# Moving the wait for the next rows behind other TensorE work, and reordering the first attention

### Which function is being tuned?

```python
# first attention (layer 0)
q, k, v = split_heads(x @ Wq + bq), split_heads(x @ Wk + bk), split_heads(x @ Wv + bv)
scores = einsum('bhqd,bhkd->bhqk', q, k) / sqrt(32) + beta * adj
scores = where(adj > 0, scores, -9e15)
out = einsum('bhqk,bhkd->bhqd', softmax(scores), v)
x = layernorm(x + out)
...
# second attention (layer 2), bias = adj + adj
q, k, v = x @ Wq.T, x @ Wk.T, x @ Wv.T + bv
scores = einsum('bqhd,bkhd->bhqk', q, k) * 384 ** -0.5 + bias
p = softmax(where(any(scores != 0), scores, -inf))
out = einsum('bhqk,bkhd->bqhd', p, v) @ Wo.T + bo
x = layernorm(x + out)
```

### Which lines change?

Four things are altered in the streams of TensorE and ScalarE. In the second attention the wait for both parts of the next rows stands right before the Q products. In the first attention only six of the nine products of Q's first block are issued at the start of a step, and the other three after the scores and the head mixing. There too, all four groups of transposes of the second graph's weights are issued before the first graph's heads go back to row form. ScalarE copies Q's first half after one group of exponentials instead of two, and the second half after the second group.

```diff
@@ -406,24 +406,26 @@
                     pe.wait_ge(w_hi_ready, blocks_before(ph["p"]) + C * n + c + 1)
                     pe.wait_ge(w_lo_ready, blocks_before(ph["p"]) + C * n + c + 1)
 
-                def wide(dst, s, weight, m, first=False):
+                def wide(dst, s, weight, m, first=False, part=(0, 3 * C)):
 
                     xT = {"hi": xT_hi[s], "lo": xT_lo[s]}
                     steps = [(a, b, c) for c in range(C) for a, b in (("hi", "hi"), ("hi", "lo"), ("lo", "hi"))]
-                    for n, (a, b, c) in enumerate(steps):
+                    for n, (a, b, c) in list(enumerate(steps))[part[0]:part[1]]:
                         if first and (a, b) == ("hi", "hi"):
                             await_weight(weight, c)
                         last = nc.tensor.matmul(dst, w[a][:, weight, c, m * 128:(m + 1) * 128], xT[b][:, c, :],
                                                 start=n == 0, stop=n == len(steps) - 1)
                     return last
 
-                def opening_qk(s, weight, in_psum, frees, first=False, blocks=range(C)):
-                    for m in blocks:
+                def opening_qk(s, weight, in_psum, frees, first=False, parts=((0, 3 * C),) * C):
+                    for m, part in enumerate(parts):
+                        if part[0] == part[1]:
+                            continue
                         half, n = m // 2, m % 2
-                        if n == 0:
+                        if n == 0 and part[0] == 0:
                             for free, count in frees[half]:
                                 hold(pe, free, count)
-                        last = wide(PROJ_BANKS[half][:, n * G2:(n + 1) * G2], s, weight, m, first and m == 0)
+                        last = wide(PROJ_BANKS[half][:, n * G2:(n + 1) * G2], s, weight, m, first and m == 0, part)
                         if m != 0:
                             last.then_inc(in_psum, 1)
 
@@ -521,11 +523,11 @@
                         pe.wait_ge(dT_ready, 2 * PAIRS * (before["k"] + 1))
                     q_free = [[(v_ready, 2 * J - 1)], [(v_ready, 2 * J)]]
                     ahead = opening and main and ph["masked"]
-                    if opening:
+                    whole, none, some = (0, 3 * C), (0, 0), 6
+                    if ahead:
                         pe.wait_ge(xT_hi_ready, i + 2 + P0)
                         pe.wait_ge(xT_lo_ready, i + 2 + P0)
-                    if ahead:
-                        opening_qk(o, 0, q_in_psum, q_free, start, (0,))
+                        opening_qk(o, 0, q_in_psum, q_free, start, ((0, some), none, none))
                     if main and ph["masked"]:
                         if not is_first(i):
                             weigh_values(I - 1, R0 - 2, o, 1)
@@ -538,8 +540,12 @@
                         scores(I, s, 0, is_first(i))
                         if not is_first(i):
                             mix_heads(I - 1, 1)
-                    if opening:
-                        opening_qk(o, 0, q_in_psum, q_free, start, (1, 2) if ahead else range(C))
+                    if ahead:
+                        opening_qk(o, 0, q_in_psum, q_free, start, ((some, 3 * C), whole, whole))
+                    elif opening:
+                        pe.wait_ge(xT_hi_ready, i + 2 + P0)
+                        pe.wait_ge(xT_lo_ready, i + 2 + P0)
+                        opening_qk(o, 0, q_in_psum, q_free, start)
                     if main:
                         scores(I, s, 1)
                     if start:
@@ -556,9 +562,8 @@
                             opening_v(J, o, 1)
                         if main:
                             weigh_values(I, R0, s, 0, is_first(i))
-                            transpose_prob(I, 1, range(R - 1))
+                            transpose_prob(I, 1, range(R))
                             mix_heads(I, 0)
-                            transpose_prob(I, 1, (R - 1,))
                     else:
                         if main:
                             transpose_prob(I, 0, (0, 1))
@@ -789,16 +794,20 @@
                         split_weights(0, range(C * len(ph["weights"])))
                         act.wait_ge(bq_ready, 1)
                     if main:
-                        exps(I, 0, (0, 1))
+                        exps(I, 0, (0,))
                     if ph["masked"]:
                         if opening:
-                            opening_q(J, o, (0, 1))
+                            opening_q(J, o, (0,))
+                        if main:
+                            exps(I, 0, (1,))
+                        if opening:
+                            opening_q(J, o, (1,))
                         if main:
                             exps(I, 0, (2, 3))
                             exps(I, 1, (0, 1))
                     else:
                         if main:
-                            exps(I, 0, (2,))
+                            exps(I, 0, (1, 2))
                         if opening:
                             opening_q(J, o, (0,))
                         if main:
```

### Where does the old version spend its time?

One profiled execution on the slowest core, in us unless ns is written; L12 is line 12 of the kernel. 1 busy time (PEld: TensorE's weight loads), 2 busy tenths in 40 slices (PEclk: granted clock), 3 DMA queues, 4 the chain that ended last, 5 costly groups with the idle time before them and its releaser, 6 DMA issues. The chain is left out here.

```text
span 2657.4 us, 72016 instructions
## 1 busy us (share of the span) xinstructions
PE 2493.9 (94%) x20544; PEld 2335.1 (88%) x20544; DVE 2296.5 (86%) x8795; ACT 1669.8 (63%) x5713; POOL 814.1 (31%) x1516
## 2 busy tenths in 40 slices
PE   7999999989999999999999888888888888999998
PEld 6888888879999999999999877877888888999998
DVE  5998888879998889999998777777777778999998
ACT  5888888874444445555555665666666665555555
POOL 1111111111111112443333444434444443333333
PEclk9999999999999999999999988989999999999999
DMA  5233322324333334434444322122221222444442
GB/s 133 70 80 80 76 74 69 80 71 106 70 69 69 69 69 124 98 96 99 96 98 110 81 60 57 43 60 59 58 54 48 59 60 71 100 99 99 99 99 78
DMA packets 636298, 211.71 MB, mean 80 GB/s; under 512 B 513008, under 2 KB 636144, under 8 KB 636144
## 3 DMA queue, kind: packets, MB, share of 16 engines
q1 hardware_dynamic: 636144, 210.19, 32.7%
HBM read 147.20 MB, written 62.91 MB: 79 GB/s over the span
## 5 line engine op out<-in xcount | busy, mean ns | idle before, releaser
L761 ACT ACTIVATE prob<-score,neg_max 128x128 f32<-128x128 f32 x1536 | 596.1, 395 | 131.9 <-DVE neg_max L1039 131.9
L613 PE MATMUL bank<-w_hi,xT_hi 128*128 128x384 f32 x1728 | 597.9, 346 | 0.0
L613 PE MATMUL bank<-w_hi,xT_lo 128*128 128x384 f32 x1728 | 581.4, 336 | 0.0
L613 PE MATMUL bank<-w_lo,xT_hi 128*128 128x384 f32 x1728 | 581.2, 336 | 0.0
L416 PE MATMUL bank<-xT_hi,w_hi 128*128 128x256 f32 x1152 | 336.6, 292 | 27.3 <-ACT w_hi L682 15.6
L613 PEld LDWEIGHTS bank<-w_lo,xT_hi 128*128 128x128 f32 x1728 | 325.2, 188 | 0.0
L613 PEld LDWEIGHTS bank<-w_hi,xT_hi 128*128 128x128 f32 x1728 | 324.8, 188 | 0.0
L416 PE MATMUL bank<-xT_lo,w_hi 128*128 128x256 f32 x1152 | 324.7, 282 | 0.0
L416 PE MATMUL bank<-xT_hi,w_lo 128*128 128x256 f32 x1152 | 324.4, 282 | 0.0
L613 PEld LDWEIGHTS bank<-w_hi,xT_lo 128*128 128x128 f32 x1728 | 324.3, 188 | 0.0
L761 ACT ACTIVATION_READ_ACCUMULATOR prob<-score,neg_max 128x1 f32 x1536 | 297.3, 194 | 0.0
(11 more groups left out here) (125 smaller groups left out, 6445.1 us busy)
## 6 DMA issues: line engine op xcount, KB each, us to landing
between<-y_out SPq DMA_DIRECT2D x256, 192.0 KB, 1.9
x_in<-between SPq DMA_DIRECT2D x512, 96.0 KB, 3.0
x_res<-between SPq DMA_DIRECT2D x96, 384.0 KB, 3.4
adj_in<-in_adj SPq DMA_DIRECT2D x160, 128.0 KB, 3.1
x_in<-in_x SPq DMA_DIRECT2D x128, 96.0 KB, 3.3
x_res<-in_x SPq DMA_DIRECT2D x32, 384.0 KB, 3.4
out_dram<-y_out SPq DMA_DIRECT2D x64, 192.0 KB, 1.9
w_raw<-in_L_gnn_Wk SPq DMA_DIRECT2D x2, 576.0 KB, 6.1
```

What stands on the lines that cost most here:

```text
L613: last = nc.tensor.matmul(dst, xT[a][:, c, g * N:(g + 1) * N], w[b][:, weight, c, :], start=x == 0, stop=x == len(steps) - 1)
L761: last = nc.scalar.activation(prob[g][:, r, m, :], score[g][:, r, m, :], ACT.Exp, bias=neg_max[g][:, hd:hd + 1], scale=-1.0, accum_out=p_s ...
```

### How long did it take before?

| | before |
|---|---|
| median of 3 runs | 2657.42 us (2654.7 to 2659.15) |
| profiled execution, own time | 2659.3 us |
| profiled execution, span | 2657.4 us |
| TensorE matmul busy | 2493.9 us (94%) |
| VectorE busy | 2296.5 us (86%) |
| ScalarE busy | 1669.8 us (63%) |
| GpSimd busy | 814.1 us (31%) |
| mean granted TensorE clock | 0.975 of full speed |

### Faster or slower?

Change in run time: -5.1%.

The changed kernel takes 2520.23 us (median of 4 runs, 2518.95 to 2523.12) against 2657.45 us before (4 runs). The ratio is 0.9486, with a 95% interval of 0.947 to 0.9503: 137 us, or 5.1%, faster. The forecast was 2548 us, range 2515 to 2595.

The account below looks back on a forecast made before the run. TensorE was taken to set the pace in the second attention, with VectorE the next limit. From 2657 us, net 98 us there and 11 us in the first attention were taken off: 2548 us, range 2515 to 2595.

Parts of the forecast that it names:

- The stall and what hides it: Second attention, TensorE's row wait at each step's start: 31 x 3.2 = 100 us, covered by some 4 us of other TensorE work.
- The clock: Second attention, TensorE's granted clock 0.94 against 1.00: half-speed time partly returns, at most 0.06 of some 740 us.
- new short waits at the head mixing: Second attention, TensorE: new waits at the head mixing, taken as covered by the half-speed time that goes.
- VectorE following: Second attention: VectorE, idle 3.34 us before the mixed heads' low part, can follow by 3.3 us a step, about 103 us.
- the next limit: Second attention: beyond the 3.3 us a step by which it can follow, VectorE becomes what limits the step.
- The first attention: First attention, TensorE already 96% busy: earlier scores and Q copy aim at waits of 13.5 and 9.9 us; 11 us counted.
- The payback: First attention: the reordered exponentials pay back part of what the earlier scores and Q copy gain; no separate size given.
- The way to the other side: Each step bound by VectorE's and ScalarE's chain at the old period plus 0.3 us, about 2667 us; chance of slower 0.02.

### Why was the prediction right, and where its sizes were off?

**The main cause.** In the second attention TensorE began each step by waiting for rows that only the Q products read. Moving the wait to the Q products, alone, took the kernel from 2656.8 to 2536.9 us, 120 of the 137 us of the whole change. It acts twice. The idle time goes: over 31 steps of that attention TensorE was idle for 102.6 us before and for 26.9 us after. And TensorE no longer falls to its 1.2 GHz level behind most stalls: its busy time for the same matmuls went from 633.6 to 592.7 us with the wait alone moved, and to 590.0 us with the whole change.

**The stall and what hides it: right, the sum a little high.** The prediction took 3.2 us x 31 = 100 us of stall and said that some 4 us of other work would cover it. The trace before has 30 such stalls in these 31 steps, 28 listed under GpSimd's low part (90.3 us) and two of 2.2 and 2.4 us that ended as GpSimd did but are listed under "issue": 94.9 us. All went. In one step of the changed kernel GpSimd was done with the rows 1.4 us before Q asked for them. With the wait put behind the weighing of the values only, so that less work hides it, 2.1 us a step stayed and the kernel took 2581.8 us.

**The clock: priced rightly, then written off; this is the main miss.** The prediction gave the return of the half-speed time as at most 0.06 of 740 us, which is 44 us, and then set all of it against new short waits at the head mixing, so that it stood in the sum with nothing. The busy time fell by 43.7 us, as priced. It was the new waits that were mis-sized: the wait for the low part of the heads to be mixed went from 2.0 to 21.4 us in this stage, less than half of what was set aside for it. So 43.7 - 19.4 = 24 us belonged in the sum. With the 94.9 us of stalls that makes the 119 us measured for the stage, where 98 were forecast.

That the clock is a cost of its own was shown by filling the stall of the unchanged kernel with 21 useless matmuls a step: the granted clock of the stage went from 0.93 to 0.99, and the kernel became 29 us faster though it did more. How much half-speed time there was can be read from the granted clock before, 0.93 over the 736 us of the stage: 2 x 0.07 x 736 = 103 us at 1.2 GHz. The Trainium skill ("TensorE: Matmul & The Clock Gate", section "HAM oscillation — how this bites in real kernels") puts the penalty of such time at half of it; by that rule it would be 51 us as an estimate. The busy times of this trace give 43.7 us, somewhat less. TensorE stood idle for some 9 us of its slow time and lost nothing there, which explains a part of the difference; the rest is open.

**VectorE following: right in kind, set too low.** The prediction let VectorE follow by the 3.34 us for which it stood idle before the low part of the heads to be mixed, 103 us in all. The stage went down by 119.3 / 31 = 3.85 us a step. VectorE had a second gap that the prediction left out, the wait for TensorE's scores: 54.2 us before, 27.1 us after. Most of that difference was the slow clock: the scores behind a stall took 1.67 us and now take 0.95 us, and with the stall left in place and only filled with useless matmuls, this wait was already down to 33.2 us. VectorE was named as the next limit, but TensorE is nearer to being it: in the changed kernel TensorE is busy for 590 of the 617 us and VectorE for 555, and VectorE holds TensorE up for 21.4 us.

**The first attention: mis-sized.** The prediction counted 11 us of two waits of 13.5 and 9.9 us, and expected the reordered exponentials to pay part back. Measured alone, with the row wait of the second attention left in its old place, this part gave 16.5 us. ScalarE's new order alone gave 7 us (TensorE's wait of 9.9 us for the Q copy gone, another grown from 0.6 to 2.4 us), the split of Q's first block alone 9 us (TensorE's wait of 12.5 us for VectorE's scores down to 3.8 us). The payback was there, but small. The two account for 16.1 us; what the reordered transposes do alone was not measured.

**The way to the other side** (GpSimd's subtraction under VectorE's score work and late exponentials binding each step at the old period, about 2667 us) did not come. The period of the stage fell from 23.7 to 19.9 us, VectorE's busy time there was 559.6 us before and 555.2 us after, and GpSimd's subtraction took 1.81 us in one step of the changed kernel against 1.80 us before.

### What carries over to other kernels?

Put each wait right before the first instruction that reads the data, and not at the top of the loop body: on an engine with its own stream everything behind the wait is held up as well. Where TensorE stalls in every step, count the stall twice: as idle time, and as the slower clock behind it. A first estimate of the second is the missing share of the granted clock times the length of the stage, here 0.07 x 736 = 52 us against 43.7 us measured. When summing up, give the clock and the new waits a term each; setting one against the other hid 24 us here.

### What was not expected of the hardware?

Useless work made the kernel faster. 21 matmuls of 128x256 in each of 31 steps, 83 us in all, put into stalls that stayed where they were, cut 29 us from the time (ratio 0.9888, 0.9872 to 0.9905), since the granted clock in that stage went from 0.93 to 0.99. And the drop of the clock does not need a long stall: in the kernel before, most stalls of about 2.7 us had one at their end or just behind them. Shorter ones had few. With the wait behind the weighing of the values, the first part of the stage, with stalls of mostly 2.8 us, had a granted clock of 0.94, and the second part, with stalls of 1.6 to 1.7 us, one of 0.98.
